# Half 0 of LN2 and expert 1's half 0 moved ahead, in an adaLN block with attention and eight experts

## The chip, the cores and the metric

The kernel runs on one Trainium2 chip, on all 8 cores. Each core computes 512 tokens by itself; no core talks to another. The metric is the device time in microseconds of the slowest core.

## The reference

The block has width D = 128, 4 x 1024 tokens, 512 keys, and 8 experts with a hidden width of 512:

```python
mod = (_silu(L0_c) @ L0_wmod).reshape(L0_c.shape[0], 6, 1, -1)
sa, ca, ga, sb, cb, gb = ...
ga = (2 * (ga >= 0) - 1) * jnp.maximum(jnp.abs(ga), 0.25)
gb = (2 * (gb >= 0) - 1) * jnp.maximum(jnp.abs(gb), 0.25)
h = _layernorm(x) * (1 + ca) + sa
x = x + ga * attention(h, k, v)      # softmax(h k^T * scale) v, scale from h[:, ::step]
h = _layernorm(x) * (1 + cb) + sb
x = x + gb * ffn(h)                  # 8 dense GELU experts, weighted by a softmax over the top 2 logits
```

## The kernel before, in words

Everything is float32. A core holds its 512 tokens as four tiles of 128 (TT = 4); tiles 0 and 1 are half 0, tiles 2 and 3 are half 1 (`half(h)`, 256 columns each in transposed form).

Each engine has one queue whose order is written out by hand, with semaphores between the queues. There is no planner. The stages are these.

- *Front.* GpSimd makes the identity, TensorE does `FILL_START` products of the identity with itself (`fill`, L258), which compute nothing that is used. Then come the product for shift and scale (L274), the transpose of the scaling rows, `FILL_KEYS` fills, the transposes of the normalized input (L264), those of the scaled keys, the product for the attention gate ga (L289) and those for the second shift and scale and the gate gb (L292).
- *Attention.* `scores(t)` (L301) writes one PSUM bank for each tile; VectorE takes the maximum (`maxima`, L613); ScalarE takes exponentials (`exps`, L464); TensorE transposes them (`turn_probs`) and ScalarE copies them out (`probs_T`, L469); `sums(t)` (L319) multiplies by vg, the values times ga (L633). `sums(0)` also waits for the copy of the second shift and scale (L637), which frees a PSUM bank. Between these, VectorE's `hi_w` (L619) rounds the weights of experts 0 and 1 to fp32r in four parts, and GpSimd's `split_w` (L248) computes the four remainders.
- *LN2.* VectorE adds the attention (`residual(t)`, L661), takes the statistics (L666, L670, L675); GpSimd takes the inverse root (`root(1, h)`, L238); VectorE normalizes (`normalize2(h)`, L680); TensorE transposes (`turn_input2(h)`); ScalarE applies scale and shift and rounds (`input2_T(h)`, h2hi, L486); VectorE makes the full input h2 (`full_input`, L688) and the remainder h2lo (`split_input`, L694). TensorE also transposes the residual (`turn_residual`, L344), which ScalarE copies out (x2T, L511), and does `FILL_NORM` fills between.
- *Experts.* A product by rounded operands is three: wlo x h2hi (L361), whi x h2hi (L362) and whi x h2lo (L365). `up` fills four PSUM banks, one for each chunk of 128 hidden units; chunk j of the next call waits for the GELU that reads chunk j of the call before. ScalarE takes the GELU (`gelu`, L495), then for experts 2 to 7 rounds it (`round_units`, L502); for experts 0 and 1 VectorE rounds (L723). VectorE makes the remainder (`rest_units`, L730), and `down` (L397 to L399) has three products again. Experts 0 and 1 (`EARLY = 2`) run by halves of the tokens, in the order (0, half 0), (1, 0), (0, 1), (1, 1); experts 2 to 7 run over all 512. `up_first` (L367) is expert 0's half 0: it does the products with h2hi first and those with h2lo behind them, with the transposes of half 1 between. The rounding of the weights of experts 2 to 7 is ScalarE's (`hi_w`, L448) and their remainder VectorE's (`low_w`, L747).
- *Routing.* `logits(h)` (L350) are turned into gates beside the experts. ScalarE loads its Exp table for them and then the Gelu table again (`table`, L438). The gates go through DRAM to be spread over the partitions (`gbc`), and VectorE multiplies and adds each expert's output (`gate`, `add`).

All inputs are requested at the start, on SyncE's queue and, for x, on ScalarE's. The weights of the eight experts come last.

## Time and profile before

| | us |
|---|---|
| runs shown | 82.08 and 85.42 |
| their median | 83.75 |
| the profiled execution | 81.1 |
| its span, slowest core (6) | 79.6 |
| spans of the 8 cores | 78.1 to 79.6 |
| busy on core 6: TensorE, VectorE, ScalarE, GpSimd | 66.9, 60.2, 54.1, 9.2 |

The span runs from the first to the last instruction of a core; the execution's own time is 1.5 us longer than the span of its slowest core. The granted clock is a share of TensorE's full rate of 2.4 GHz: 0.50 is 1.2 GHz. A product of float32 operands appears as two passes, so six fills are twelve instructions. Times in timelines are from the start of the span, and instructions of one kind in a row stand on one line.

### The profile page before, as it was taken

How to read it: one execution, taken by the hardware profiler on the slowest of the kernel's cores; microseconds unless marked ns; L12 is line 12 of the kernel's file. 1: busy time of each engine (PE TensorE's matmuls, PEld its weight loads, DVE VectorE, ACT ScalarE, POOL GpSimd, SP SyncE). 2: the span in 40 equal slices, each digit the busy share in tenths (PEclk: the TensorE clock that was granted, in tenths of full speed). 3: DMA queues.
4: the chain of work that ended last, by engine and by line, in shares of the span. 5: the costliest groups of instructions: out<-in, count | busy, mean ns of one | idle time of the engine just before them, and what ended most of it. 6: DMA issues, size and time to landing. Idle time of an engine off the chain costs nothing.

```text
span 79.6 us, 1487 instructions; the slowest of 8 cores (78.1 to 79.6 us)
## 1 busy us (share of the span) xinstructions
PE 66.9 (84%) x377; PEld 56.5 (71%) x377; DVE 60.2 (76%) x131; ACT 54.1 (68%) x90; POOL 9.2 (12%) x16
## 2 busy tenths in 40 slices
PE   0943999895997689999999999999999999989500
PEld 0922996255995579998999788778788887859400
DVE  0009928999877639989899847959879999879880
ACT  2501370393699479999789999999999999980000
POOL 3002700654740300000000000000000000000000
PEclk9999559999999999999999999999999999999975
DMA  0987999999600000000000299991000000000003
GB/s 0 199 144 247 296 330 317 348 323 295 243 21 0 0 4 0 0 0 0 0 12 8 50 94 181 334 371 33 0 0 0 0 4 0 0 0 0 0 0 132
DMA packets 3335, 7.93 MB, mean 100 GB/s; under 512 B 376, under 2 KB 888, under 8 KB 3328
## 3 DMA queue, kind: packets, MB, share of 16 engines
q1 hardware_dynamic: 3184, 7.58, 34.1%
q10 hardware_dynamic: 144, 0.26, 1.4%
q8 instruction: 3, 0.05, 0.3%
q14 instruction: 4, 0.03, 0.1%
HBM read 7.57 MB, written 0.28 MB: 99 GB/s over the span
## 4 chain that ended last, share of the span: by engine, by line
PE 68%; DVE 9%; issue 7%; DMA 6%; ACT 4%; DVEq 1%; ACTq 0%
PE ps L361 10%; PE ps L365 10%; PE ps L362 9%; PE ps L397 7%; PE ps L398 7%; PE ps L399 7%; DMA first_sb<-first 6%; PE ps L319 5%; PE ps L264 4%; PE ps L260 4%; PE ps L301 4%; ACT gel L495 2%; DVE vg L633 2%; DVE acc L742 2%; ACT sphi L502 1%
## 5 line engine op out<-in xcount | busy, mean ns | idle before, releaser
L730 DVE TENSOR_TENSOR splo<-gel,sphi 128x1024 fp32r<-128x1024 f32 x16 | 19.6, 1223 | 5.0 <-ACT sphi L502 4.6
L495 ACT ACTIVATE gel<-ps,late_sb 128x512 f32<-128x512 f32 (+1 forms) x40 | 21.1, 605 | 0.2 <-PE ps L365 0.2
L361 PE MATMUL ps<-h2hi,wlo 128*128 128x512 f32 (+1 forms) x40 | 14.1, 356 | 1.6 <-ACT h2hi L486 1.3
L397 PE MATMUL ps<-sphi,wlo 128*128 128x256 f32 (+1 forms) x44 | 14.9, 339 | 0.3 <-issue 0.3
L398 PE MATMUL ps<-splo,whi 128*128 128x256 f32 (+1 forms) x44 | 14.6, 333 | 0.0
L399 PE MATMUL ps<-sphi,whi 128*128 128x256 f32 (+1 forms) x44 | 14.6, 333 | 0.0
L502 ACT ACTIVATE sphi<-gel 128x1024 fp32r<-128x1024 f32 x12 | 12.7, 1061 | 2.4 <-PE ps L399 0.8
L362 PE MATMUL ps<-h2hi,whi 128*128 128x512 f32 (+1 forms) x40 | 13.8, 349 | 0.0
L365 PE MATMUL ps<-h2lo,whi 128*128 128x512 f32 (+1 forms) x40 | 13.6, 351 | 0.0
L397 PEld LDWEIGHTS ps<-sphi,wlo 128*128 128x128 f32 x44 | 8.3, 188 | 1.9 <-issue 1.0
L361 PEld LDWEIGHTS ps<-h2hi,wlo 128*128 128x128 f32 x40 | 7.5, 188 | 2.9 <-issue 1.9
L398 PEld LDWEIGHTS ps<-splo,whi 128*128 128x128 f32 x44 | 8.3, 189 | 0.9
L399 PEld LDWEIGHTS ps<-sphi,whi 128*128 128x128 f32 x44 | 8.3, 188 | 0.9
L362 PEld LDWEIGHTS ps<-h2hi,whi 128*128 128x128 f32 x40 | 7.5, 188 | 1.0
L747 DVE TENSOR_TENSOR wlo<-wraw,whi 128x512 fp32r<-128x512 f32 x12 | 8.2, 681 | 0.0
L365 PEld LDWEIGHTS ps<-h2lo,whi 128*128 128x128 f32 x40 | 7.3, 188 | 1.1
L260 PE MATMUL ps<-ident 128*128 128x128 f32 x28 | 6.0, 388 | 1.9 <-POOL ident L228 1.9
L260 PEld LDWEIGHTS ps<-ident 128*128 128x128 f32 x28 | 5.3, 288 | 1.9 <-issue 1.9
L438 ACT ACT_TABLE_LOAD x4 | 5.1, 1283 | 1.6 <-POOL ident L226 1.6
L448 ACT ACTIVATE whi<-wraw 128x1024 fp32r<-128x1024 f32 x6 | 6.2, 1045 | 0.0
L464 ACT ACTIVATE gel<-ps,nmax 128x512 f32<-128x512 f32 x4 | 2.8, 688 | 4.7 <-DVE nmax L613 4.7
L248 POOL TENSOR_TENSOR wlo<-wraw,whi 128x512 fp32r<-128x512 f32 x4 | 5.1, 1271 | 7.4 <-DVE whi L619 7.4
(96 smaller groups left out, 82.6 us busy)
## 6 DMA issues: line engine op xcount, KB each, us to landing
wraw<-w SPq DMA_DIRECT2D x8, 512.0 KB, 12.7
gbc<-gates SPq DMA_DIRECT2D x8, 256.0 KB, 7.4
late_sb<-late SPq DMA_DIRECT2D x1, 540.0 KB, 7.4
x_sb<-x ACTq DMA_DIRECT2D x1, 256.0 KB, 5.1
k_sb<-k SPq DMA_DIRECT2D x1, 256.0 KB, 5.3
out<-outT SPq DMA_DIRECT2D x2, 128.0 KB, 1.7
wm_first_sb<-wm_first SPq DMA_DIRECT2D x1, 128.0 KB, 5.0
first_sb<-first SPq DMA_DIRECT2D x1, 64.5 KB, 4.8
```

What stands on the lines that cost most here:

```text
L260: pe.matmul(to[:, 0:P], ident[:, :], ident[:, :], start=True, stop=True)
L361: pe.matmul(ps_u[j][:, c], wlo[:, e, tile(j)], h2hi[:, c], start=True, stop=False)
L362: pe.matmul(ps_u[j][:, c], whi[:, e, tile(j)], h2hi[:, c], start=False, stop=False)
L365: pe.matmul(ps_u[j][:, c], whi[:, e, tile(j)], h2lo[:, c], start=False, stop=True).then_inc(s["u_ready"], 1)
L397: pe.matmul(to[:, c], lo, sphi[:, e % 2, j, c], start=(j == 0), stop=False)
L398: pe.matmul(to[:, c], hi, splo[:, e % 2, j, c], start=False, stop=False)
L399: mm = pe.matmul(to[:, c], hi, sphi[:, e % 2, j, c], start=False, stop=(j == HC - 1))
L448: act.activation(whi[:, e, :], wraw[:, e, :], ACT.Copy).then_inc(s["w_hi_act"], 1)
L495: act.activation(gel[:, e % 2, j, c], ps_u[j][:, c], ACT.Gelu, bias=b1c[:, n:n + 1]).then_inc(s["gel_ready"], 1)
L502: act.activation(split_part(sphi, e, part), split_part(gel, e, part), ACT.Copy).then_inc(s["sp_hi_act"], 1)
L730: dve.tensor_tensor(split_part(splo, e, part), split_part(gel, e, part), split_part(sphi, e, part).bitcast(F32), ALU.subtract).then_inc(s[ ...
L747: dve.tensor_tensor(wlo[:, e, c], wraw[:, e, c], whi[:, e, c].bitcast(F32), ALU.subtract).then_inc(s["w_lo_dve"], 1)
```

## The change

The number of first fills rises from 6 to 11, and the 4 fills in LN2 go. VectorE computes the gate ga directly from PSUM in four steps instead of five, and the second scale and shift directly from PSUM, both ahead of the first maximum; the steps of gb move behind the logits. `hi_w` of VectorE moves: (0, 0) behind the second maximum, the three others behind the fourth. In LN2 the second half's reciprocals, residuals and statistics stand among the first half's steps. GpSimd's `root(1, 0)` moves ahead of `split_w(1, 1)`. On TensorE `sums(1)` moves ahead of `turn_probs(2)`, `turn_input2(0)` ahead of `turn_residual(0)`, `turn_input2(1)` from within `up_first` into the middle of `up(1, 0)`, and `logits(0)` behind it. ScalarE rounds expert 2's weights behind `input2_T(0)` and expert 3's behind the last early GELU, takes `input2_T(1)` behind the sixth GELU and copies x2T behind the eighth. VectorE's `full_input(1)` and `split_input(1)` move behind `low_w(2, 0)`.

```diff
@@ -15,7 +15,7 @@
 EPS = 1e-5
 
 
-FILL_START, FILL_KEYS, FILL_NORM = 6, 4, 4
+FILL_START, FILL_KEYS = 11, 4
 
 
 def adaln_block(nc, first, x, wm_first, k, late, w, gates, out):
@@ -149,14 +149,14 @@
         ps_o = (ps[1], ps[2], ps[3])
         NO = len(ps_o)
         ps_last = (ps_o[(E - 1) % NO], ps_o[E % NO])
-        ps_fill, ps_fill2 = ps[5], ps[7]
+        ps_fill = ps[5]
 
         first_in, x_in, wm_first_in, k_in, late_in = map(sem, ("first_in", "x_in", "wm_first_in", "k_in", "late_in"))
         w_in = [sem(f"w_in{e}") for e in range(E)]
         gbc_in = [sem(f"gbc_in{e}") for e in range(E)]
         gates_out = sem("gates_out")
         names = """zeroed ident_ready cexp c1 crec sil_ready mod_ps mod_ready mod2_ps mod2_copied mod2_step mod2_ready
-            ga_ps ga_copied ga_step ga_ready k_stat k_aggr k_var k_rstd xkh_ready kfac_ps kfac_ready ks_ready ks_ps kT_ready
+            ga_ps ga_step ga_ready k_stat k_aggr k_var k_rstd xkh_ready kfac_ps kfac_ready ks_ready ks_ps kT_ready
             vg_ready stat1 aggr1 var1 rstd1 xhat1 ht_ps ht_ready scores_ready nmax_ready exp_done pt_ps pt_ready
             av_done rinv_ready x2_done stat2 aggr2 var2 rstd2 xhat2 h2_ps h2_ready h2_hi h2_split x2T_ps
             log_ps lg_ready top_ready dlt_ready keep_ready ex_ready em_ready esum_ready einv_ready wgt_ready
@@ -247,10 +247,11 @@
                     c = slice(part * H, (part + 1) * H)
                     pool.tensor_tensor(wlo[:, e, c], wraw[:, e, c], whi[:, e, c].bitcast(F32), ALU.subtract).then_inc(s["w_lo_pool"], 1)
 
-                for e in range(2):
-                    split_w(e, 0)
-                    split_w(e, 1)
+                split_w(0, 0)
+                split_w(0, 1)
+                split_w(1, 0)
                 root(1, 0)
+                split_w(1, 1)
                 root(1, 1)
 
             @block.tensor
@@ -305,7 +306,7 @@
                     if t == 0:
                         pe.wait_ge(s["kfac_ready"], 1)
                     elif t == 1:
-                        pe.wait_ge(s["ga_copied"], 1)
+                        pe.wait_ge(s["ga_step"], 2)
                     else:
                         pe.wait_ge(s["pt_ready"], t - 1)
                     turn(ps_pt[t % 2], probs[:, t, :].rearrange("p (c n) -> p c n", c=KC)).then_inc(s["pt_ps"], 1)
@@ -314,6 +315,7 @@
                     pe.wait_ge(s["pt_ready"], t + 1)
                     if t == 0:
                         pe.wait_ge(s["vg_ready"], 1)
+                        pe.wait_ge(s["mod2_ready"], 1)
                         pe.wait_ge(s["mod2_copied"], 1)
                     for j in range(KC):
                         mm = pe.matmul(ps_av[t][:, 0:D], pt[:, t, tile(j)], vg[:, j, :], start=(j == 0), stop=(j == KC - 1))
@@ -326,8 +328,8 @@
                 scores(3)
                 turn_probs(1)
                 sums(0)
+                sums(1)
                 turn_probs(2)
-                sums(1)
                 turn_probs(3)
                 sums(2)
                 sums(3)
@@ -371,18 +373,17 @@
                     pe.wait_ge(s["x2_done"], TT)
                     for j in range(HC):
                         up_rounded(0, j, half(0))
-                    turn_input2(1)
                     pe.wait_ge(s["h2_split"], 1)
                     for j in range(HC):
                         up_rest(0, j, half(0))
 
-                def up(e, h=None):
+                def up(e, h=None, chunks=range(HC)):
 
                     c = slice(0, GT) if h is None else half(h)
                     if h is not None:
                         pe.wait_ge(s["h2_split"], h + 1)
                     wait_low(pe, e, 0)
-                    for j in range(HC):
+                    for j in chunks:
 
                         pe.wait_ge(s["gel_ready"], chunks_up_to(e, j, h) - HC)
                         up_rounded(e, j, c)
@@ -399,13 +400,14 @@
                         mm = pe.matmul(to[:, c], hi, sphi[:, e % 2, j, c], start=False, stop=(j == HC - 1))
                     return mm
 
+                turn_input2(0)
                 turn_residual(0)
-                fill(FILL_NORM, ps_fill2)
-                turn_input2(0)
                 turn_residual(1)
                 up_first()
+                up(1, 0, range(0, HB))
+                turn_input2(1)
+                up(1, 0, range(HB, HC))
                 logits(0)
-                up(1, 0)
                 up(0, 1)
                 logits(1)
                 up(1, 1)
@@ -476,8 +478,6 @@
                 exps(3)
                 probs_T(2)
                 probs_T(3)
-                hi_w(2)
-                hi_w(3)
                 table(ACT.Gelu, 1)
 
                 def input2_T(h):
@@ -507,17 +507,21 @@
                     act.activation(gbc[:, E - 1, :], gbc[:, E - 1, :], ACT.Copy, scale=mod[:, GB:GB + 1]).then_inc(s["gbc_ready"], 1)
 
                 input2_T(0)
+                hi_w(2)
+                act.wait_ge(late_in, 16)
+                for j in range(HC):
+                    gelu(0, j, 0)
+                gelu(1, 0, 0)
+                gelu(1, 1, 0)
+                input2_T(1)
+                gelu(1, 2, 0)
+                gelu(1, 3, 0)
                 act.wait_ge(s["x2T_ps"], 2)
                 act.activation(x2T[:, :], ps_x2T[:, :], ACT.Copy).then_inc(s["acc_ready"], 1)
-                act.wait_ge(late_in, 16)
-                input2_T(1)
-                gelu(0, 0, 0)
-                gelu(0, 1, 0)
-                gelu(0, 2, 0)
-                gelu(0, 3, 0)
-                for e, h in EARLY_ORDER[1:]:
+                for e in range(EARLY):
                     for j in range(HC):
-                        gelu(e, j, h)
+                        gelu(e, j, 1)
+                hi_w(3)
                 table(ACT.Exp, 0)
                 act.wait_ge(s["dlt_ready"], 1)
                 act.activation(ex[:, :, :], dlt[:, :, :], ACT.Exp).then_inc(s["ex_ready"], 1)
@@ -602,52 +606,41 @@
                 dve.tensor_copy(kT[:, :], ps_k[:, :]).then_inc(s["kT_ready"], 1)
 
                 dve.wait_ge(s["ga_ps"], 1)
-                dve.tensor_copy(ga[:, 0, :], ps_ga[:, 0:D]).then_inc(s["ga_copied"], 1)
-                dve.wait_ge(s["ga_copied"], 1)
-                dve.tensor_scalar(ga[:, 1, :], ga[:, 0, :], 0.0, 2.0, ALU.is_ge, ALU.mult).then_inc(s["ga_step"], 1)
-                dve.scalar_tensor_tensor(out=ga[:, 2, :], in0=ga[:, 0, :], scalar=-1.0, in1=ga[:, 0, :],
-                                         op0=ALU.mult, op1=ALU.max).then_inc(s["ga_step"], 1)
+                dve.tensor_scalar(ga[:, 1, :], ps_ga[:, 0:D], 0.0, 2.0, ALU.is_ge, ALU.mult).then_inc(s["ga_step"], 1)
+                dve.wait_ge(s["mod2_ps"], 1)
+                dve.tensor_copy(mod[:, SB:SB + 1], ps_mod2[:, SB:SB + 1])
+                dve.tensor_scalar(mod[:, CB:CB + 1], ps_mod2[:, CB:CB + 1], 1.0, None, ALU.add).then_inc(s["mod2_ready"], 1)
+                dve.wait_ge(s["ga_step"], 1)
+                dve.scalar_tensor_tensor(out=ga[:, 2, :], in0=ga[:, 1, :], scalar=-1.0, in1=ps_ga[:, 0:D],
+                                         op0=ALU.add, op1=ALU.mult).then_inc(s["ga_step"], 1)
+                dve.tensor_copy(gsgn[:, 1:2], ps_mod2[:, GB:GB + 1]).then_inc(s["mod2_copied"], 1)
+                dve.wait_ge(s["ga_step"], 2)
+                dve.tensor_scalar(ga[:, 2, :], ga[:, 2, :], 0.25, None, ALU.max).then_inc(s["ga_step"], 1)
 
                 def maxima(t):
                     dve.wait_ge(s["scores_ready"], t + 1)
                     dve.tensor_reduce(nmax[:, t:t + 1], ps_s[t][:, :], AX_X, ALU.max, negate=True).then_inc(s["nmax_ready"], 1)
-
 
                 def hi_w(e, part):
                     dve.wait_ge(w_in[e], 16)
                     c = slice(part * H, (part + 1) * H)
                     dve.tensor_copy(whi[:, e, c], wraw[:, e, c]).then_inc(s["w_hi_dve"], 1)
 
-                hi_w(0, 0)
                 maxima(0)
-                dve.wait_ge(s["ga_step"], 2)
-                dve.tensor_scalar(ga[:, 2, :], ga[:, 2, :], 0.25, None, ALU.max).then_inc(s["ga_step"], 1)
-                maxima(1)
                 dve.wait_ge(s["ga_step"], 3)
                 dve.scalar_tensor_tensor(out=ga[:, 0, :], in0=ga[:, 1, :], scalar=-1.0, in1=ga[:, 2, :],
                                          op0=ALU.add, op1=ALU.mult).then_inc(s["ga_ready"], 1)
-                hi_w(0, 1)
+                maxima(1)
+                hi_w(0, 0)
                 maxima(2)
                 dve.wait_ge(s["ga_ready"], 1)
                 dve.wait_ge(late_in, 16)
                 dve.tensor_tensor(vg[:, :, :], v_sb, ga[:, 0, :].unsqueeze(1).to_broadcast([P, KC, D]),
                                   ALU.mult).then_inc(s["vg_ready"], 1)
-
-                dve.wait_ge(s["mod2_ps"], 1)
-                dve.tensor_copy(mod[:, SB:GB + 1], ps_mod2[:, SB:GB + 1]).then_inc(s["mod2_copied"], 1)
+                maxima(3)
+                hi_w(0, 1)
                 hi_w(1, 0)
-                dve.wait_ge(s["mod2_copied"], 1)
-                dve.tensor_scalar(mod[:, CB:CB + 1], mod[:, CB:CB + 1], 1.0, None, ALU.add).then_inc(s["mod2_ready"], 1)
-                dve.tensor_scalar(gsgn[:, 0:1], mod[:, GB:GB + 1], 0.0, 2.0, ALU.is_ge, ALU.mult).then_inc(s["mod2_step"], 1)
-                dve.scalar_tensor_tensor(out=gsgn[:, 1:2], in0=mod[:, GB:GB + 1], scalar=-1.0, in1=mod[:, GB:GB + 1],
-                                         op0=ALU.mult, op1=ALU.max).then_inc(s["mod2_step"], 1)
-                maxima(3)
                 hi_w(1, 1)
-                dve.wait_ge(s["mod2_step"], 2)
-                dve.tensor_scalar(gsgn[:, 1:2], gsgn[:, 1:2], 0.25, None, ALU.max).then_inc(s["mod2_step"], 1)
-                dve.wait_ge(s["mod2_step"], 3)
-                dve.scalar_tensor_tensor(out=mod[:, GB:GB + 1], in0=gsgn[:, 0:1], scalar=-1.0, in1=gsgn[:, 1:2],
-                                         op0=ALU.add, op1=ALU.mult).then_inc(s["mod2_ready"], 1)
 
 
                 def inverses(h):
@@ -684,7 +677,7 @@
 
                 def full_input(h):
                     dve.wait_ge(s["h2_hi"], h + 1)
-                    dve.wait_ge(s["mod2_ready"], 2)
+                    dve.wait_ge(s["mod2_ready"], 1)
                     dve.tensor_scalar(h2[:, half(h)], ps_h2[h][:, 0:HALF], mod[:, CB:CB + 1], mod[:, SB:SB + 1],
                                       ALU.mult, ALU.add).then_inc(s["h2_ready"], 1)
 
@@ -696,26 +689,24 @@
 
                 inverses(0)
                 residual(0)
-                inverses(1)
+                statistics2(0)
                 residual(1)
-                statistics2(0)
                 statistics2(1)
                 aggregate2(0)
                 aggregate2(1)
                 variances2(0)
+                inverses(1)
                 residual(2)
+                normalize2(0)
                 statistics2(2)
-                normalize2(0)
                 residual(3)
                 statistics2(3)
+                full_input(0)
                 aggregate2(2)
                 aggregate2(3)
                 variances2(1)
-                full_input(0)
+                split_input(0)
                 normalize2(1)
-                split_input(0)
-                full_input(1)
-                split_input(1)
 
 
                 def round_units(e, part):
@@ -747,6 +738,8 @@
                     dve.tensor_tensor(wlo[:, e, c], wraw[:, e, c], whi[:, e, c].bitcast(F32), ALU.subtract).then_inc(s["w_lo_dve"], 1)
 
                 low_w(2, 0)
+                full_input(1)
+                split_input(1)
                 round_units(0, 0)
                 rest_units(0, 0)
                 round_units(1, 0)
@@ -764,12 +757,22 @@
                                   ALU.subtract).then_inc(s["dlt_ready"], 1)
                 dve.tensor_tensor(keep[:, :, :], lg[:, :, :], top[:, :, 1:2].to_broadcast([P, TT, E]),
                                   ALU.is_ge).then_inc(s["keep_ready"], 1)
+                dve.wait_ge(s["mod2_copied"], 1)
+                dve.tensor_scalar(gsgn[:, 0:1], gsgn[:, 1:2], 0.0, 2.0, ALU.is_ge, ALU.mult).then_inc(s["mod2_step"], 1)
                 round_units(0, 1)
+                dve.wait_ge(s["mod2_step"], 1)
+                dve.scalar_tensor_tensor(out=gsgn[:, 1:2], in0=gsgn[:, 0:1], scalar=-1.0, in1=gsgn[:, 1:2],
+                                         op0=ALU.add, op1=ALU.mult).then_inc(s["mod2_step"], 1)
                 rest_units(0, 1)
+                dve.wait_ge(s["mod2_step"], 2)
+                dve.tensor_scalar(gsgn[:, 1:2], gsgn[:, 1:2], 0.25, None, ALU.max).then_inc(s["mod2_step"], 1)
                 dve.wait_ge(s["ex_ready"], 1)
                 dve.wait_ge(s["keep_ready"], 1)
                 dve.tensor_tensor(em[:, :, :], ex[:, :, :], keep[:, :, :], ALU.mult).then_inc(s["em_ready"], 1)
                 round_units(1, 1)
+                dve.wait_ge(s["mod2_step"], 3)
+                dve.scalar_tensor_tensor(out=mod[:, GB:GB + 1], in0=gsgn[:, 0:1], scalar=-1.0, in1=gsgn[:, 1:2],
+                                         op0=ALU.add, op1=ALU.mult).then_inc(s["mod2_ready"], 1)
                 dve.wait_ge(s["em_ready"], 1)
                 dve.tensor_reduce(esum[:, :], em[:, :, :], AX_X, ALU.add).then_inc(s["esum_ready"], 1)
                 dve.wait_ge(s["esum_ready"], 1)
```

## Rows read from the trace of the kernel before

**Rows 1.** Spans and mean granted TensorE clock of the two slowest cores.
```profile
core 6: 79.6 us, clock 0.960
core 7: 79.3 us, clock 0.961
```

**Rows 2.** TensorE's timeline, core 6: start us, us, what.
```profile
1.94 2.90 PE L260 MATMUL ps<-ident 128*128 128x128 f32 x12 [1.94 <-POOL ident L228]
7.13 0.68 PE L274 MATMUL ps<-sil,wm_first_sb 128*128 128x128 f32 x4 [2.30 <-DVE sil L554]
...
8.24 2.02 PE L260 MATMUL ps<-ident 128*128 128x128 f32 x8
...
12.89 2.81 PE L301 MATMUL ps<-kT,ht 128*128 128x512 f32 x6 [0.16 <-DVE kT L602]
...
18.78 1.13 PE L319 MATMUL ps<-vg,gel 128*128 128x128 f32 x8 [0.93 <-DVE mod L637]
...
26.59 0.35 PE L361 MATMUL ps<-h2hi,wlo 128*128 128x256 f32 x1 [1.29 <-ACT h2hi L486]
...
29.35 0.36 PE L361 MATMUL ps<-h2hi,wlo 128*128 128x256 f32 x1 [0.35 <-ACT gel L495]
...
30.87 0.30 PE L361 MATMUL ps<-h2hi,wlo 128*128 128x256 f32 x1
...
34.05 0.28 PE L365 MATMUL ps<-h2lo,whi 128*128 128x256 f32 x1
```

**Rows 3.** The same view of core 7, fills and scores.
```profile
6.28 1.16 PE L260 MATMUL ps<-ident 128*128 128x128 f32 x8
...
11.36 4.52 PE L301 MATMUL ps<-kT,ht 128*128 128x512 f32 x6
```

**Rows 4.** Stretches, cores 6 and 7: length; busy TensorE, loads, VectorE, ScalarE, GpSimd; clock; DMA.
```profile
8.30:11.70 3.40, 3.40 (x17) 3.22 (x17) 1.88 (x10) 2.18 (x6) 1.30 (x2) 0.50 1.00 311
...
11.70:15.20 3.50, 3.50 (x5) 1.33 (x4) 1.66 (x5) 0.78 (x2) 1.26 (x1) 0.51 1.01 328
```

**Rows 5.** VectorE's timeline, core 6.
```profile
17.02 1.50 DVE L633 TENSOR_TENSOR vg<-late_sb,ga 128x512 f32<-128x512 f32 x1
...
19.64 1.04 DVE L619 CAST whi<-wraw 128x512 fp32r<-128x512 f32 x1
...
20.96 0.17 DVE L656 RECIPROCAL rinv<-rsum 128x2 f32<-128x2 f32 x1
...
23.40 0.29 DVE L666 BATCH_NORM_STATS2 st<-x_sb 128x6 f32<-128x128 f32 x1
23.88 0.60 DVE L680 TENSOR_SCALAR xh<-x_sb,mv,rstd 128x128 f32<-128x128 f32 x2 [0.19 <-POOL rstd L238]
...
27.38 0.42 DVE L694 TENSOR_TENSOR h2lo<-h,h2hi 128x256 fp32r<-128x256 f32 x1
29.01 0.55 DVE L688 TENSOR_SCALAR h<-ps,mod 128x256 f32<-128x256 f32 x1 [1.22 <-ACT h2hi L486]
29.73 0.42 DVE L694 TENSOR_TENSOR h2lo<-h,h2hi 128x256 fp32r<-128x256 f32 x1 [0.17 <-DVE h L688]
```

**Rows 6.** ScalarE's timeline, core 6.
```profile
22.27 1.99 ACT L448 ACTIVATE whi<-wraw 128x1024 fp32r<-128x1024 f32 x2
...
25.68 0.55 ACT L486 ACTIVATE h2hi<-ps,mod 128x256 fp32r<-128x256 f32 x1
...
28.74 4.49 ACT L495 ACTIVATE gel<-ps,late_sb 128x256 f32<-128x256 f32 x12
...
40.07 1.06 ACT L502 ACTIVATE sphi<-gel 128x1024 fp32r<-128x1024 f32 x1 [0.79 <-PE ps L399]
```

**Rows 7.** GpSimd's timeline, core 6.
```profile
16.71 1.27 POOL L248 TENSOR_TENSOR wlo<-wraw,whi 128x512 fp32r<-128x512 f32 x1 [1.42 <-DVE whi L619]
19.14 1.27 POOL L248 TENSOR_TENSOR wlo<-wraw,whi 128x512 fp32r<-128x512 f32 x1 [1.16 <-DVE whi L619]
...
23.08 0.69 POOL L238 TENSOR_TENSOR rstd<-veps,mhalf 128x2 f32<-128x2 f32 x1 [0.92 <-DVE veps L675]
```

## The prediction

> **What bounds the kernel now.** I read the spans of the cores first. Core 6 sets the time: 79.6 us of span inside an execution of 81.1 us, so 1.5 us lie around it. Core 7 is next with 79.3 us, and both show a mean granted clock near 0.96 [rows 1]. Then the timeline of TensorE on core 6 [rows 2]. The scores begin at 12.89 us (call this A), the first sums at 18.78, the first expert product at 26.59 (A+13.70; I call this moment U), the second expert's half 0 at 29.35, half 1 at 30.87, and the last early product starts at 34.05 and lies close to A+21.3. From 29.35 to the end of the experts nothing else is idle on TensorE, so whatever shifts A+21.3 shifts the end. ScalarE is the second reader: at 40.07 it waits 0.79 us for TensorE (row of sphi), and after that its timeline has no wait for another engine up to the last rounding [rows 6]. Once it starts late there, it ends late. The kernel has two bounds that run at one rate, and neither has spare time to give back.
>
> The slow cores are slow in front. Core 6 runs at a granted clock of 0.50 from 8.3 to 11.7 us [rows 4], after TensorE stood idle from 4.84 (1.94+2.90) to 7.13: its four key fills take 2.02 us, on core 7 the same take 1.16 [rows 2, 3]. Core 7 falls later: 0.51 from 11.7 to 15.2 us [rows 4], and its first scores take 4.52 us where core 6 needs 2.81 [rows 2, 3].
>
> **The change part by part**, in times of core 6.
>
> *11 fills.* Six fills are 12 passes in 2.90 us, 0.24 each, at the lower of the two rates (1.2 GHz) [rows 2]. Eleven are 22 passes: 5.3 us at that rate, to 7.2; less if the clock rises on the way, for a pass at 2.4 GHz is 0.11-0.15 (1.16/8) [rows 3]. On core 6 the modulation product comes at 7.13 anyway, so nothing waits; on a core whose sil is ready at 5.2 the fills delay it, but there the scores wait for the late DMA. The gain is at most the 0.86 us of the key fills plus the slower transposes, say 1.0, on core 6. Core 7 stands only 0.3 behind [rows 1] and its fall comes from a later lull that these fills do not touch. So the slowest core gains 0.3 to 1.0: I take -0.6; the bounds are -1.7 (both falls go away, 4.52-2.81) and 0.
>
> *gate and modulation steps.* The ga and shift/scale steps move to before the first maximum, where VectorE waits for the scores. hi_w(0,0) goes behind the second maximum. vg then lies where it does now, behind one rounding and one maximum, and it meets the same obstacle. vg takes 1.50 us from 17.02, and GpSimd's split runs from 16.71 to 17.98: vg ends 0.54 us after GpSimd [rows 5, 7]. The rounding at 19.64 takes 1.04 us beside the split of 19.14 to 20.41; a free one takes about 0.4. So vg gains only 0.5 (no second rounding ahead). The first sums move from A+5.9 to A+5.4.
>
> The Trainium skill, SBUF — State Buffer, section "Who interferes with whom", says that VectorE and GpSimd share a port pair that one instruction holds for its whole length, by order of issue. The trace agrees: 1.50 and 1.04 us above.
>
> *LN2 of half 0.* Before, the reciprocals start at 20.96 (A+8.07) and the normalized half 0 is there at 23.88+0.60=24.48, 3.52 us later [rows 5]. After, three roundings stand behind the last maximum instead of one (ga's last step and vg moved up). Maximum 3 ends near A+5.8, roundings follow at 5.7, 6.0 and 6.4. GpSimd starts a split about 0.2 after a rounding ends (as 19.14 stands to its source), near A+6.3: a tie with the third rounding. If VectorE wins, the reciprocals start at A+6.7; if GpSimd wins, at A+7.9. The new order puts one statistics (0.29, [rows 5]) and a wait of its own between the residuals: 3.9 instead of 3.5 (bounds 3.5 and 4.0). Second meeting: GpSimd's queue is now root(1,0), then split_w(1,1) with its input long ready. The split starts as the root ends, and normalize2(0), which wakes 0.1 later for the same root (23.08+0.69 to 23.88 [rows 5, 7]), finds GpSimd reading: +1.2 us (a split is 1.27). One of the two meetings is lost in my forecast: xhat2 of half 0 at A+11.8 either way. From there to U it was 26.59-24.48=2.11; the activation of h2hi stood behind two roundings (1.99 us) and the table load until 25.68 [rows 6]. Those are gone: transpose 0.6, h2hi 0.56, 0.35 to TensorE: 1.6. U is at A+13.4, -0.3 against A+13.70 (bounds A+12.3 and A+14.6).
>
> *Expert 1's half 0 first.* This is the part that costs. From the end of h2hi(0) to the end of h2lo(0) it is 27.80-26.24=1.56 [rows 5, 6], so expert 0's rest starts at U+1.45, and its first GELU at U+1.9, 0.25 earlier than now. GELUs of half width go at 4.49/12=0.374 [rows 6]. The second h2hi now stands behind six of them: it starts at U+1.9+2.24=U+4.15 and ends at 4.7. VectorE's full input (0.55), its own wait (0.17) and h2lo (0.42) follow as at 29.01 and 29.73 [rows 5], 0.17 behind: U+6.0. TensorE can start half 1 of expert 0 at U+6.2; now it does so at 30.87=U+4.28. It has run out of work by then: expert 1's half 0, paced by the GELUs, the transposes and the logits end near U+4.5, so 1.7 us stand idle. The eight chunks and logits behind it take 3.3 as now. The end of the early products moves from U+7.6 to U+9.5: **+1.9** (bounds +1.4, if the GELUs start 0.5 earlier, and +2.2).
>
> *Roundings of experts 2 and 3.* hi_w(2), 1.0, hides behind h2hi(0), in the 2 us in which ScalarE waits for the first product. hi_w(3), 1.0, comes before the Exp table. ScalarE has 0.79 us free ahead of 40.07, which of the 1.0 hides about 0.65 with its own latency; **+0.3** (0 to +1.0) stays, for nothing behind it waits.
>
> *The norm fills.* Four fills between the residual transposes go. They cost 0 to 0.1, as xhat2 came at their end. But they also kept TensorE busy. After the last sums (A+10.3) TensorE now has three pairs of transposes, some 0.7 us of 3.1, until U. On core 6 an idle 2.3 us in front was followed by the fall to 0.50 [rows 2, 4]. Eight cores get this lull, and the slowest counts. If the clock falls, the eight rounded passes take 1.9 instead of 0.95 (half hidden by the wait for h2lo), and the GELUs start some 0.6 later, with 0.3 from the next chunks: **+0.9** (0 to +1.7, the cost of core 7's fall). I hold it more likely than not and take it.
>
> Sum: -0.6-0.3+1.9+0.3+0.9=**+2.2 us**: 83.3 against the profiled 81.1. The runs shown are 82.08 and 85.42, median 83.75; on the lower one the sum gives 84.3, on the median 85.95. I forecast between them, 85.1 us.
>
> **Rivals.**
> 1. *No fall of the clock, one meeting with GpSimd*: +1.3, within 2% (83.75+1.3=85.0). For it: the lull at 24.9 to 26.6 now costs no core its clock.
> 2. *VectorE wins both meetings*: U at A+12.3, or 12.4 if the root queues behind a split: another -1.0. With the clock kept +0.3, with it lost +1.2: 84.1 to 84.9. Against it: the split is ahead of the normalization in GpSimd's queue.
> 3. *GpSimd wins both*: U at A+14.6, +1.2 on top: +3.4 with the clock, 87.1. It needs GpSimd's start within 0.1 us at the tie of A+6.3.
> 4. *The other side: faster.* All eight cores keep 2.4 GHz from the eleven fills to the experts, which takes away both front falls (-1.7), VectorE wins the meetings (U -1.3), and the loss behind U stays +2.2 at most +1.4+0: -1.7 or a little more, 82.0. One mechanism decides: whether the longer first fills carry the clock over the late DMA's lull. Core 7's fall after a busy start speaks against it.
>
> **How the numbers follow.** The forecast 0.38, rival 1 0.25, rival 2 0.17, rival 3 0.10, rival 4 0.10. Over 2% (1.7 us of 83.75, about what a measurement can tell) slower: the forecast's 0.38 less 0.04 for its lower edge, rival 3's 0.10, and 0.03 of rival 1: 0.47. Faster 0.10. Within 0.43. Range 81.8 to 88.0: rival 4 below, rival 3 with the upper bound of the gap above; the forecast alone 84.0 to 86.3.
>
> **What would show it.** The first expert product at 13.4 us behind the scores; a normalization of half 0 or a third rounding that takes 1 us more than its length, beside a split; TensorE idle some 1.7 us before expert 0's half 1, ended by VectorE's h2lo; ScalarE without a wait at the rounding of expert 2; a granted clock of 0.5 on some cores around U. I am wrong if half 1 of expert 0 starts less than 5.5 us after the first product, or if the front alone gains over 1.5 us on the slowest core.

## The result and the profile after

The changed kernel is slower. Its runs have a median of 83.42 us (82.59 to 84.48), those of the kernel before, measured beside it, 82.2 us (80.44 to 85.64). The ratio of the two is 1.032, with a 95% interval of 1.023 to 1.041, or some 2.6 us. It is more than the 1.2 us between the medians, because all ratios here leave out the executions that ran long, and of the ten of the kernel before that leaves two (80.44 and 80.46 us). The profiled execution took 82.97 us, against 81.1. The forecast was +2.2 us, and 85.1 us for the time (range 81.8 to 88.0). The direction held, and the size lies between the two readings; of the terms, one part of the sum came out with the wrong sign and one had a larger price in another place.

The spans and granted clocks of four of the eight cores:

```profile
core 0: 81.2 us, clock 0.982
...
core 2: 81.1 us, clock 0.972
core 3: 81.4 us, clock 0.975
...
core 5: 80.3 us, clock 0.982
```

The spread in front is gone: no core is 1 us behind all others. Core 3 is the slowest, core 5 the fastest. TensorE's timeline on core 3 (start, length, what, in brackets the idle time ahead and its end):

```profile
11.47 2.82 PE L302 MATMUL ps<-kT,ht 128*128 128x512 f32 x6
...
16.94 2.02 PE L321 MATMUL ps<-vg,gel 128*128 128x128 f32 x16 [0.52 <-DVE vg L638]
...
24.03 0.41 PE L265 MATMUL ps<-ident,xh 128*128 128x128 f32 x2 [1.76 <-DVE xh L673]
...
25.51 0.36 PE L363 MATMUL ps<-h2hi,wlo 128*128 128x256 f32 x1 [0.62 <-ACT h2hi L486]
...
30.53 0.51 PE L352 MATMUL ps<-late_sb,h 128*128 128x8 f32 x4
32.47 0.36 PE L363 MATMUL ps<-h2hi,wlo 128*128 128x256 f32 x1 [1.43 <-DVE h2lo L687]
```

The same on core 6, which kept its clock, first product of expert 0 and first product of its half 1:

```profile
25.30 0.36 PE L363 MATMUL ps<-h2hi,wlo 128*128 128x256 f32 x1 [0.62 <-ACT h2hi L486]
...
31.55 0.35 PE L363 MATMUL ps<-h2hi,wlo 128*128 128x256 f32 x1 [1.58 <-DVE h2lo L687]
```

Scores at 11.47, first sums 5.47 us later, first product 14.04 us later [rows 2: 5.89 and 13.70]. The line to look at is the last: half 1 of expert 0 starts 6.96 us behind the first product on core 3 and 6.25 on core 6, after 1.4 to 1.6 us of idle TensorE that VectorE's h2lo ends. Before it was 4.28 [rows 2]. VectorE, core 3:

```profile
17.11 2.16 DVE L627 CAST whi<-wraw 128x512 fp32r<-128x512 f32 x3
19.19 0.15 DVE L649 RECIPROCAL rinv<-rsum 128x2 f32<-128x2 f32 x1
...
22.43 1.45 DVE L673 TENSOR_SCALAR xh<-x_sb,mv,rstd 128x128 f32<-128x128 f32 x2 [0.32 <-POOL rstd L238]
...
27.38 0.60 DVE L673 TENSOR_SCALAR xh<-x_sb,mv,rstd 128x128 f32<-128x128 f32 x2 [0.66 <-POOL rstd L238]
...
30.96 0.54 DVE L681 TENSOR_SCALAR h<-ps,mod 128x256 f32<-128x256 f32 x1 [2.38 <-ACT h2hi L486]
31.68 0.43 DVE L687 TENSOR_TENSOR h2lo<-h,h2hi 128x256 fp32r<-128x256 f32 x1 [0.17 <-DVE h L681]
```

GpSimd, core 3:

```profile
17.73 2.67 POOL L248 TENSOR_TENSOR wlo<-wraw,whi 128x512 fp32r<-128x512 f32 x2 [1.69 <-DVE whi L627]
21.63 0.69 POOL L238 TENSOR_TENSOR rstd<-veps,mhalf 128x2 f32<-128x2 f32 x1 [1.23 <-DVE veps L668]
22.28 1.26 POOL L248 TENSOR_TENSOR wlo<-wraw,whi 128x512 fp32r<-128x512 f32 x1
26.44 0.83 POOL L238 TENSOR_TENSOR rstd<-veps,mhalf 128x2 f32<-128x2 f32 x1 [2.90 <-DVE veps L668]
```

Read the two together. The three roundings of 17.11 take 2.16 us, where three free ones would take some 1.1; the first of two splits runs from 17.73 to about 19.0, and the reciprocals start at 19.19. The normalization of half 0 takes 1.45 us instead of 0.60 [rows 5], beside the split of 22.28 that starts as the root ends. VectorE lost both of the meetings that the prediction describes, not one of the two.

ScalarE, core 3: h2hi of half 0, the rounding of expert 2's weights behind it, h2hi of half 1, and the first rounding of expert 2's GELUs.

```profile
24.59 0.56 ACT L486 ACTIVATE h2hi<-ps,mod 128x256 fp32r<-128x256 f32 x1 [2.49 <-PE ps L265]
25.05 1.05 ACT L450 ACTIVATE whi<-wraw 128x1024 fp32r<-128x1024 f32 x1
...
30.23 0.56 ACT L486 ACTIVATE h2hi<-ps,mod 128x256 fp32r<-128x256 f32 x1
...
41.95 1.06 ACT L502 ACTIVATE sphi<-gel 128x1024 fp32r<-128x1024 f32 x1
```

The last row has no wait in front; before, ScalarE had waited 0.79 us there for TensorE [rows 6]. The granted clock of core 3 in two stretches (length, TensorE's busy time and instructions, clock, DMA share, GB/s):

```profile
26.20:29.60 3.40, 3.33 (x16) 0.50 0.01 2
29.60:36.00 6.40, 4.97 (x43) 1.00 0.00 0
```

Cores 2 and 3 fell to 0.50 shortly after the first product, the other six did not.

Five distances, taken from the timelines of each core, carry the comparison. The first down product is the first instruction of `down` on TensorE; the rounding is ScalarE's first of expert 2's GELUs.

| us | before, core 6 | before, all | after, core 3 | after, clock kept |
|---|---|---|---|---|
| scores start | 12.89 | 10.99-12.89 | 11.47 | 11.00-11.90 |
| to reciprocals | 8.07 | 8.06-9.18 | 7.72 | 7.71-7.73 |
| to first product | 13.70 | 13.70-14.81 | 14.04 | 14.03-14.05 |
| first product to first down | 7.57 | 7.57-7.61 | 10.27 | 9.57-9.61 |
| down to rounding | 5.91 | 5.91-5.93 | 6.17 | 6.17 |
| rounding to end of span | 39.5 | 39.5-39.7 | 39.5 | 39.5-39.6 |

From profile to profile: -1.42 in front, +0.34 to the first product, +2.70 behind it (2.0 of them on every core), +0.26 at the rounding: +1.9, which is 82.97-81.1. On cores that keep their clock the distances hardly vary, in the changed kernel by 0.05 us, so an edit of a few tenths can be read in them when the time of the slowest core can't show it.

The two distances ahead of the first product are less even in the kernel before. On its cores 1 to 4, whose clock did not fall, the first product came 14.11 to 14.31 us behind the scores, not 13.70. They start their scores early, and `hi_w(0, 0)`, which stands ahead of the first maximum there, waits 0.35 to 0.58 us for its weights. VectorE on core 3 of the kernel before:

```profile
12.34 0.43 DVE L619 CAST whi<-wraw 128x512 fp32r<-128x512 f32 x1 [0.58 <-DMA wraw<-w]
```

The change moved this rounding behind the second maximum. Against those cores the changed kernel's 14.04 is 0.1 to 0.3 us less, against cores 0, 5 and 6 it is 0.34 more. The early cores do not set the time, so the 0.34 is what counts.

### The profile page after: what moved, and what is told of

The parts are those of the page before. It is cut to its first block, busy times and chain, and to the rows that moved or that the text cites. A ratio compares the mean times of both kernels' runs of the same rounds, so it can differ in the third digit from the quotient of the medians.

```text
span 81.4 us, 1495 instructions; the slowest of 8 cores (80.3 to 81.4 us)
## 1 busy us (share of the span) xinstructions
PE 68.0 (84%) x379; PEld 56.9 (70%) x379; DVE 61.4 (75%) x131; ACT 54.6 (67%) x90; POOL 9.4 (11%) x16
## 3 DMA queue, kind: packets, MB, share of 16 engines
HBM read 7.57 MB, written 0.28 MB: 96 GB/s over the span
## 4 chain that ended last, share of the span: by engine, by line
PE 57%; DVE 10%; DMA 10%; issue 9%; ACT 5%; SPq 2%; DVEq 1%; POOL 1%; ACTq 0%; POOLq 0%
PE ps L363 10%; PE ps L367 10%; DMA late_sb<-late 10%; PE ps L364 9%; PE ps L398 7%; PE ps L400 7%; PE ps L399 7%; PE ps L302 3%; DVE whi L627 3%; ACT gel L495 2%; DVE acc L733 2%; ACT h2hi L486 1%; ACT sphi L502 1%; PE ps L265 1%; ACT gel L466 1%
## 5 line engine op out<-in xcount | busy, mean ns | idle before, releaser
L363 PE MATMUL ps<-h2hi,wlo 128*128 128x512 f32 (+1 forms) x40 | 14.7, 370 | 2.1 <-DVE h2lo L687 1.4
L399 PE MATMUL ps<-splo,whi 128*128 128x256 f32 (+1 forms) x44 | 14.6, 332 | 0.0
L364 PE MATMUL ps<-h2hi,whi 128*128 128x512 f32 (+1 forms) x40 | 14.3, 361 | 0.0
L367 PE MATMUL ps<-h2lo,whi 128*128 128x512 f32 (+1 forms) x40 | 14.3, 373 | 0.0
L367 PEld LDWEIGHTS ps<-h2lo,whi 128*128 128x128 f32 x40 | 8.0, 208 | 1.2 <-issue 0.2
L364 PEld LDWEIGHTS ps<-h2hi,whi 128*128 128x128 f32 x40 | 8.0, 200 | 1.0
```

Of the source, the lines that this page charges most:

```text
L363: pe.matmul(ps_u[j][:, c], wlo[:, e, tile(j)], h2hi[:, c], start=True, stop=False)
L364: pe.matmul(ps_u[j][:, c], whi[:, e, tile(j)], h2hi[:, c], start=False, stop=False)
L367: pe.matmul(ps_u[j][:, c], whi[:, e, tile(j)], h2lo[:, c], start=False, stop=True).then_inc(s["u_ready"], 1)
L399: pe.matmul(to[:, c], hi, splo[:, e % 2, j, c], start=False, stop=False)
```

## The experiments

The same distances for every run (cores that kept their clock behind the scores). A fall is a stretch at a granted clock of about 0.5. The first lull is TensorE's idle time between the last sums and the first product, the second that ahead of expert 0's half 1. The column of falls has how many of the eight cores fell there in the profiled execution, and the time that it cost each; falls in front are not counted. Ratios are to the kernel before, run beside each; where there is none, the times stand as they are. The changed kernel was not run again beside its variants, so a difference of up to 0.01 from its 1.032 is not shown by the ratios: the intervals overlap.

| run | to recipr. | to first product | to first down | to rounding | falls | time, ratio to before |
|---|---|---|---|---|---|---|
| changed | 7.72 | 14.04 | 9.60 | 6.17 | 2, +0.6 | 1.032 |
| split behind roots | 7.73 | 13.19 | 9.75 | 6.17 | 4, +1.5 | median 83.58 beside 80.26 |
| both waits removed | 6.30 | 12.49 | 9.60 | 6.17 | 5, +1.5 | median 82.68 beside 80.26 |
| third rounding alone | 6.30 | 13.02 | 9.60 | 6.17 | 7, +1.5 | 83.16 and 84.10 beside 80.41 |
| half 1 after 3 GELUs | 7.72 | 14.04 | 9.32 | 6.17 | 2, +0.7 | 1.031 |
| fills in first lull | 7.72 | 14.05 | 9.60 | 6.17 | 3, +1.5 | 1.039 |
| fills in both lulls | 7.73 | 14.06 | 9.60 | 6.17 | none | 1.027 |
| experts' order back | 7.72 | 14.04 | 8.05 | 6.18 | 3, +2.1 | 1.029 |
| expert 3 beside 2 | 7.72 | 14.04 | 9.60 | 5.92 | 2, +0.6 | one run, 82.48 beside 80.41 |
| six first fills | 7.73 | 14.04 | 9.60 | 6.17 | 4, +0.6 | 1.040 |
| before, 11 fills | 8.07 | 13.70 | 7.69 | 5.92 | none | 0.997 |
| both parts | 6.30 | 12.50 | 8.14 | 6.67 | none | 0.9965 |
| both parts, mended | 6.30 | 12.50 | 8.17 | 5.92 | none | 0.990 |

**Is it GpSimd's split that holds the normalization?**

```diff
                 root(1, 0)
-                split_w(1, 1)
                 root(1, 1)
+                split_w(1, 1)
```

> The changed kernel with GpSimd's split_w(1, 1) behind both roots. If GpSimd's split holds the normalization of half 0 (theory of the port): the two normalizations together take 0.60 us instead of 1.45, the first expert product comes at 13.2 us behind the scores instead of 14.04, and the time falls by 0.85 us, ratio to before 1.02. If the 1.45 us have another cause (the wait for the root, a slow form): the normalization stays at 1.45 and the time does not move.

Measured: the rounding stretch, the normalization of half 0 and that of half 1, VectorE on core 1:

```profile
17.11 2.17 DVE L627 CAST whi<-wraw 128x512 fp32r<-128x512 f32 x3
...
22.44 0.60 DVE L673 TENSOR_SCALAR xh<-x_sb,mv,rstd 128x128 f32<-128x128 f32 x2 [0.32 <-POOL rstd L238]
...
26.56 1.48 DVE L673 TENSOR_SCALAR xh<-x_sb,mv,rstd 128x128 f32<-128x128 f32 x2 [0.66 <-POOL rstd L238]
```

0.60 instead of 1.45, and the first product 13.19 us behind the scores: the distance fell by the 0.85 expected. The split now meets the normalization of half 1 (1.48), and the first down product comes 0.15 later behind the first product. The time did not fall. Its median was 83.58 us beside 80.26: four cores fell to 0.5 between 30 and 35 us and lost 1.5 us there. The port theory holds for the distance; the expected time was wrong, for the clock took it back.

**And the third rounding?** As above, and

```diff
                 hi_w(1, 0)
-                hi_w(1, 1)
...
                 normalize2(1)
+                hi_w(1, 1)
```

> As the run before, and VectorE's rounding hi_w(1, 1) moved from ahead of the reciprocals to behind normalize2(1). If the third rounding waits for GpSimd's split (port): the reciprocals start at 6.8 us behind the scores instead of 7.72, the first expert product at 12.2 to 12.5, and the time is 1.5 to 1.8 us below the changed kernel, ratio to before 1.01. If the roundings take their time for another reason, only one rounding's 0.4 us goes: ratio 1.015 or more. ScalarE or the sums of tiles 2 and 3 may be late next, which would hold the first product at 13 or more.

VectorE, core 5: the two roundings left, the reciprocals, the residual of tile 2, the normalization.

```profile
16.58 0.75 DVE L627 CAST whi<-wraw 128x512 fp32r<-128x512 f32 x2
17.25 0.15 DVE L648 RECIPROCAL rinv<-rsum 128x2 f32<-128x2 f32 x1
...
20.95 0.35 DVE L653 SCALAR_TENSOR_TENSOR x_sb<-ps,rinv,x_sb 128x128 f32<-128x128 f32 x1 [0.98 <-PE ps L321]
21.21 0.59 DVE L672 TENSOR_SCALAR xh<-x_sb,mv,rstd 128x128 f32<-128x128 f32 x2
```

The two roundings take 0.75, and the reciprocals start at 6.30 us behind the scores, 1.42 earlier; of that, one free rounding is some 0.35, and the rest was the wait. The first product is at 12.49, in the span expected, but near its end. Of the 2.27 us that the two waits give (1.42 and 0.85) only 1.55 reach it: `residual(2)`, which stands ahead of `normalize2(0)`, now waits 0.98 us for TensorE's sums of tile 2 and holds half 0 with it. An order with the normalization ahead of that residual was not run. The median is 82.68 beside 80.26, as five cores fell. Core 5, with its clock kept, ended at 78.7 us, 1.6 before core 5 of the changed kernel.

A later run took the third rounding away alone, behind variances2(0), with GpSimd's order of the changed kernel:

```diff
-                hi_w(1, 1)
...
                 variances2(0)
+                hi_w(1, 1)
                 inverses(1)
```

> The changed kernel with VectorE's hi_w(1, 1) behind variances2(0) instead of ahead of the reciprocals; GpSimd's order stays, so split_w(1, 1) still stands right behind root(1, 0). If both waits are for GpSimd's splits and each stands for itself: the reciprocals start at 6.3 us behind the scores instead of 7.72, the normalization still takes 1.45, and the first product comes at 13.4 to 13.7 (14.04 now, 12.49 with both waits removed), because root(1, 0) queues behind split_w(1, 0). If removing the first wait alone were enough, the first product would come at 12.6.

```profile
17.42 0.15 DVE L648 RECIPROCAL rinv<-rsum 128x2 f32<-128x2 f32 x1
...
21.39 1.13 DVE L672 TENSOR_SCALAR xh<-x_sb,mv,rstd 128x128 f32<-128x128 f32 x2
```

Reciprocals at 6.30 as expected, the normalization at 1.13 instead of 1.45 (the split had started 0.5 ahead of it), the first product at 13.02, earlier than 13.4. So the expectation that the second wait would stay whole failed. The two waits are separate, but they do not add up plainly: the residual of tile 2, which again waits for TensorE, brings VectorE to the normalization some 0.4 us after the root has ended, and less of the split is left.

**What makes half 1 late?**

```diff
-                up(1, 0, range(0, HB))
+                up(1, 0, range(0, 1))
                 turn_input2(1)
-                up(1, 0, range(HB, HC))
+                up(1, 0, range(1, HC))
...
-                for j in range(HC):
+                for j in range(HC - 1):
                     gelu(0, j, 0)
-                gelu(1, 0, 0)
-                gelu(1, 1, 0)
                 input2_T(1)
+                gelu(0, HC - 1, 0)
+                gelu(1, 0, 0)
+                gelu(1, 1, 0)
```

> The changed kernel with half 1's transposes behind one chunk of up(1, 0) instead of two, and ScalarE's input2_T(1) behind three GELUs instead of six. If the 1.4 to 1.6 us of idle TensorE ahead of expert 0's half 1 come from ScalarE's order: h2hi of half 1 starts 1.1 us earlier, expert 0's half 1 starts 5.2 us behind the first product (6.25 now on a core that keeps its clock), and the time falls by 1.0 to 1.1 us, ratio 1.018. If VectorE or GpSimd sets half 1 instead (its normalization is late), the start stays above 6 and the time moves by less than 0.3.

This expectation failed: the first down product moved by 0.28, not by 1.0, and the ratio is 1.031 (1.027 to 1.035). Core 7, ScalarE, VectorE and GpSimd:

```profile
27.59 1.21 ACT L495 ACTIVATE gel<-ps,late_sb 128x256 f32<-128x256 f32 x3 [1.23 <-PE ps L367]
29.49 0.57 ACT L486 ACTIVATE h2hi<-ps,mod 128x256 fp32r<-128x256 f32 x1 [0.70 <-PE ps L265]
```

```profile
26.39 0.17 DVE L669 TENSOR_SCALAR veps<-mv 128x2 f32<-128x2 f32 x1
...
27.64 0.60 DVE L674 TENSOR_SCALAR xh<-x_sb,mv,rstd 128x128 f32<-128x128 f32 x2 [0.66 <-POOL rstd L238]
```

```profile
26.70 0.83 POOL L238 TENSOR_TENSOR rstd<-veps,mhalf 128x2 f32<-128x2 f32 x1 [2.90 <-DVE veps L669]
```

h2hi of half 1 now stands idle 0.70 us for TensorE's transposes, and these had just got the normalization (27.64 to 28.24), which had waited for the root (26.70), which had waited for eps at 26.39. That step stands behind full_input(0), and so behind h2hi of half 0. ScalarE's order and VectorE's order are late by about the same; moving one shows the other.

So all of it was put back in one run: transposes in up_first, logits(0) ahead of expert 1, input2_T(1) ahead of the GELUs, VectorE's steps in the order before.

```diff
                 statistics2(3)
-                full_input(0)
                 aggregate2(2)
                 aggregate2(3)
                 variances2(1)
-                split_input(0)
+                full_input(0)
                 normalize2(1)
+                split_input(0)
+                full_input(1)
+                split_input(1)
...
+                input2_T(1)
+                for e in range(EARLY):
+                    for j in range(HC):
+                        gelu(e, j, 0)
...
```

> The changed kernel with the order around half 1 put back as it was before the change: half 1's transposes within expert 0's first products, logits of half 0 ahead of expert 1, input2_T(1) ahead of all GELUs, VectorE's statistics steps of half 1 ahead of full_input(0), full_input(1) and split_input(1) at once behind it. The rest of the change stays. Theory of the order: expert 0's half 1 starts 4.3 us behind the first product instead of 6.25, the first down product 7.6 instead of 9.6, no clock fall between 30 and 36 us, and the time is 2.0 us below the changed kernel or more, ratio to before 1.00 (0.995 to 1.01). If the GELUs or the products of half 0 set half 1 in any order, it stays over 5.5 and the ratio over 1.02.

On five cores the first down product came 8.05 us behind the first product, 1.55 earlier than in the changed kernel; 0.4 of the 2.0 us stayed (half 0's LN2 is further ahead of half 1's than before, and TensorE waits for half 1's normalization within up_first). These cores span 78.9 to 79.5 us. The other three fell to 0.50 from 25.8 to 32.5 us, lost 2.1, and set the time: 1.029 (1.024 to 1.034), not 1.00. The order is the cause of the distance, but how much of it is ScalarE's, VectorE's and TensorE's own was not run apart; the expected time was wrong, again by the clock.

**What does the clock cost?** First with 7 fills between sums(3) and turn_input2(0), then also with 6 between logits(0) and up(0, 1):

```diff
+                fill(7, ps[7])
                 turn_input2(0)
...
                 logits(0)
+                fill(6, ps[2])
                 up(0, 1)
```

> The changed kernel with 7 fills between the last sums and the transposes of half 0. If the lull costs the clock: no core shows a granted clock of 0.5 between 24 and 30 us (cores 2 and 3 did), and the slowest core gains up to 0.7 us; as other cores keep their clock at nearly the same span, the time falls by only 0.2 to 0.7, ratio 1.025 to 1.03. If the falls come from the later gap, they stay. The fills themselves are hidden: 1.5 us of 1.76 idle.

> The changed kernel with 7 fills between the last sums and half 0's transposes, and 6 fills between the logits of half 0 and expert 0's half 1. Theory of the clock: no core shows 0.5 in the experts, the first down product is 9.6 us behind the first product on all eight cores, the slowest core gains 0.7 to 1.5 us against the run with the first fills alone (which fell in the second lull on three cores): ratio 1.02. If the falls have another cause than idle TensorE, they stay and so does the ratio of 1.03 to 1.04. The last of the six fills may delay half 1 by 0.1.

The stretch behind the second lull, core 1, with the first fills alone (length, busy TensorE, loads, VectorE, ScalarE, GpSimd; clock, DMA share, GB/s):

```profile
32.20:35.60 3.40, 3.40 (x19) 3.40 (x18) 3.10 (x8) 2.11 (x5) 0.00 (x0) 0.51 0.02 5
```

and with both:

```profile
32.20:35.60 3.40, 3.40 (x31) 3.40 (x31) 3.15 (x4) 2.67 (x8) 0.00 (x0) 1.00 0.02 5
```

The first fills did away with the falls near the first product, and gave worse ones: three cores fell behind the second lull, at 1.55 us each, where a fall near the first product costs 0.55 to 0.7. Ratio 1.039 (1.036 to 1.043), where 1.025 to 1.03 was expected: no gain, and by the point estimates a loss against the changed kernel's 1.032 (1.023 to 1.041). With both fills no core falls, all eight need 9.56 to 9.61 us to the first down product, and the ratio is 1.027 (1.024 to 1.030), where 1.02 was expected. No other distance moved, so what took the falls away is the work put into TensorE's idle time. The forecast charged the clock in one lull and left out the dearer one: a fall near the first product costs 0.6, in the kernels where it came later 1.5. Three executions of the changed kernel, of 84.28 to 84.48 us, have one core 1.8 to 2.1 us behind the median core at a lower mean clock, which fits a late fall; no trace of them was kept.

**The front.** Eleven first fills in the kernel before, and six in the changed one:

```diff
-FILL_START, FILL_KEYS, FILL_NORM = 6, 4, 4
+FILL_START, FILL_KEYS, FILL_NORM = 11, 4, 4
```

> The kernel before with 11 first fills instead of 6, nothing else. Theory: no core falls to 0.5 ahead of the scores as core 6 did; the scores start at 11.0 to 11.9 us on all cores; the slowest core gains up to 1.0 us where a core had fallen, none where not: ratio 0.99 to 1.00. If the fills only delay the modulation product, the scores start later on all cores and the ratio is 1.01.

> The changed kernel with 6 first fills instead of 11, nothing else. Theory: some core falls to 0.5 ahead of the scores in some executions and starts them up to 1.5 us later (12.9 in the kernel before), others start at 10.9 to 11.8 as with 11 fills; the slowest core loses 0 to 1.0 us: ratio 1.03 to 1.045. If the fills delay the front of most cores, they start 0.3 earlier and the ratio falls below 1.03.

The kernel before with 11 fills: 0.997 (0.993 to 1.000); scores at 10.9 to 11.7 us, no fall in front. The changed one with 6: 1.040 (1.033 to 1.047), and in its profile core 6 ran at 0.50 from 11.2 to 17.8 us and ended at 84.2. Both ratios lie in the range expected, but neither shows a gain: the first interval reaches 1.000, and 1.040 overlaps the changed kernel's 1.032 (1.023 to 1.041). The fills take away the fall of core 6's kind, ahead of the scores. They don't forbid one within the scores: it came from 11.8 to 15.2 us on core 5 of the run with three GELUs, whose slowest core it made, and on core 0 of the last run below.

The single executions show more than the ratios. The kernel before, with six fills, took over 81.5 us in 9 of 37 executions beside these experiments; in 8 of the 9 one core ended over 2 us behind the median core at a mean granted clock of 0.998 to 1.000, so by something else than a recorded fall. In none of the 67 executions of kernels with 11 first fills did a core end that far behind at such a clock. No trace of such an execution was kept, and what the fills change there stays open.

**ScalarE's later rounding.**

```diff
                 input2_T(0)
                 hi_w(2)
+                hi_w(3)
...
-                hi_w(3)
                 table(ACT.Exp, 0)
```

> The changed kernel with ScalarE's rounding of expert 3 directly behind that of expert 2, where ScalarE waits for the first product. If the later rounding is what holds the rounding of expert 2 (6.17 us behind the first down product, 5.92 in the kernel before): 5.92 here and the end 0.25 us earlier. If TensorE's down product sets it, it stays at 6.17. The first GELU is ready 2.2 us behind the end of h2hi, the two roundings take 2.0: the distance from the first product to the first down product stays at 9.6.

ScalarE, core 6:

```profile
40.59 1.06 ACT L502 ACTIVATE sphi<-gel 128x1024 fp32r<-128x1024 f32 x1 [0.84 <-PE ps L400]
```

5.92 as expected, and the wait for TensorE is back (0.84). All of the 0.25 is hi_w(3); hi_w(2) costs nothing. The distance to the first down product stayed at 9.60, as expected.

**A version of both.** The LN2 of half 0 with both waits for GpSimd removed, the experts' order back, expert 2's rounding ahead of the Gelu table and expert 3's behind x2T, 2 fills while TensorE waits for h2hi.

```diff
                 probs_T(3)
+                hi_w(2)
                 table(ACT.Gelu, 1)
...
                 act.activation(x2T[:, :], ps_x2T[:, :], ACT.Copy).then_inc(s["acc_ready"], 1)
+                hi_w(3)
                 input2_T(1)
...
                 turn_residual(1)
+                fill(2, ps[7])
                 up_first()
```

> Attention and LN2 of half 0 as in the changed kernel with both waits for GpSimd removed, the experts' order as before the change, expert 2's rounding ahead of the Gelu table, expert 3's behind x2T, 2 fills while TensorE waits for h2hi. Theory: first product 12.5 us behind the scores, first down product 7.6 behind that, ScalarE's rounding of expert 2 5.9 behind that, no clock fall: the end lies 1.6 us before that of a core of the kernel before that starts its scores at the same time, ratio 0.975 to 0.985. If the roundings on ScalarE delay h2hi of half 0 or half 1, 0.3 to 1.0 of it is lost: ratio 0.99.

Ratio 0.9965 (0.994 to 0.999), where 0.975 to 0.985 was expected: the first product at 12.50 as expected, the first down product at 8.14 instead of 7.6 and the rounding at 6.67 instead of 5.9, both late. VectorE's first rounding of GELUs and GpSimd's last split, core 4:

```profile
28.36 1.79 DVE L713 CAST sphi<-gel 128x1024 fp32r<-128x1024 f32 x1
```

```profile
28.05 1.55 POOL L248 TENSOR_TENSOR wlo<-wraw,whi 128x512 fp32r<-128x512 f32 x1 [3.95 <-DVE whi L624]
```

This is a third meeting, made by putting hi_w(1, 1) behind split_input(1): 1.79 us instead of 0.69, on a VectorE that is full from there on. With that mended, the run below:

```diff
                 full_input(0)
-                normalize2(1)
                 split_input(0)
+                normalize2(1)
+                hi_w(1, 1)
                 full_input(1)
                 split_input(1)
-                hi_w(1, 1)
...
+                gelu(0, 0, 0)
                 input2_T(1)
```

with half 1's transposes behind up_first's rest.

> The run of both parts with three orders mended. VectorE's hi_w(1, 1) goes from behind split_input(1) to behind normalize2(1), where VectorE waited 1.2 us, so that GpSimd's last split no longer runs into the rounding of expert 0 (1.79 us instead of 0.69 there); split_input(0) goes ahead of normalize2(1); half 1's transposes go behind expert 0's rest, and the first GELU ahead of input2_T(1). Theory of the port and of the order: the rounding takes 0.69, the first down product comes 7.6 us behind the first product (8.14), ScalarE's rounding of expert 2 5.9 to 6.0 behind that (6.67), and the slowest core ends 1.0 to 1.3 us earlier: ratio to before 0.98 to 0.985. If VectorE's chain is full anyway, the first down product stays at 8.1 and the ratio near 0.995.

VectorE, core 4:

```profile
28.43 0.69 DVE L715 CAST sphi<-gel 128x1024 fp32r<-128x1024 f32 x1
```

The rounding takes 0.69 and the distance to ScalarE's rounding is 5.92, as the port theory has it. The first down product stayed at 8.17, so the other two orders gave nothing. ScalarE on the same core shows what holds it:

```profile
26.04 0.56 ACT L487 ACTIVATE h2hi<-ps,mod 128x256 fp32r<-128x256 f32 x1 [0.56 <-PE ps L265]
26.50 4.11 ACT L496 ACTIVATE gel<-ps,late_sb 128x256 f32<-128x256 f32 x11
```

After the first GELU it waits 0.56 us for half 1's transposes, and the other 11 GELUs then run without a gap from 26.50, 3.06 us behind the first product; in the kernel before all twelve run from 28.74 [rows 6], 2.15 behind it. Half 0 came earlier, half 1 did not come earlier by as much.

The ratio is 0.990 (0.987 to 0.993), less than the 0.98 hoped for, but this version is 1% faster than the kernel before. Core 0 of its profiled execution, ahead of and in the scores:

```profile
11.80:15.20 3.40, 3.40 (x5) 1.39 (x5) 1.67 (x7) 0.78 (x2) 0.00 (x0) 0.51 0.98 330
```

That core ended at 79.3 us, the other seven at 76.7 to 77.9. This execution took 80.80 us, the other six 79.08 to 79.54: a fall in front, which no edit here prevents, made the longest one.

## Why the prediction was right, and where it was not

*The front, -0.6.* The profiles alone say -1.42, for the profiled execution of before had its rare fall and that of after had none. Over more executions the ratios give 0.3% (before) and 0.8% (changed), 0.2 to 0.7 us, neither clear of zero. What the forecast said of the falls holds: core 6's kind goes, core 7's stays. The size is not settled.

*LN2 of half 0, -0.3.* Wrong sign: +0.34 on the core compared. The step that failed is "One of the two meetings is lost". Both were, on all eight cores: the third rounding (reciprocals at 7.72; the forecast had 6.7 if it is won, 7.9 if it is lost) and the normalization (1.45 for 0.60). The mechanism was rival 3's, given one chance in ten, with the first product at A+14.6 there and A+14.04 measured: the lost normalization cost 0.85, not the 1.2 of a whole split. Removing them gave 0.85 and, with the third rounding moved, 1.55 in all; the rest of the 2.27 went into the wait for the sums of tile 2, which no term of the prediction has.

The Trainium skill, SBUF — State Buffer, section "Who interferes with whom", has the first to issue keep the pair for its whole instruction. The trace agrees at the tie too: two free roundings take 0.75 us (the run with both waits removed), so the third would start near 17.8, GpSimd's split started at 17.73, and VectorE waited.

*Expert 1's half 0 first, +1.9.* Measured +2.0 on each core that kept its clock (9.60-7.60); half 1 starts at 6.25 for a forecast 6.2, the idle time is 1.4 to 1.6 for 1.7. The size was right, the cause half told: the prediction named ScalarE's order alone, and the run with three GELUs showed that VectorE's order, with eps of half 1 behind full_input(0), is late by nearly as much.

*The roundings, +0.3.* Measured +0.25, and it is hi_w(3), as said.

*The clock, +0.9.* It was there, but mis-sized and mis-placed. On two cores of the profiled execution it cost 0.6 near the first product. The second lull, that of +1.9, was not seen as a danger to the clock, and a fall behind it costs 1.5. With all falls filled away the ratio goes from 1.032 to 1.027, about 0.4 us, with intervals that overlap.

*The sum.* +2.2 for some 2.6, and that is in part luck: the front and LN2 came out some 0.4 and 0.6 us dearer than forecast, the clock some 0.5 cheaper. The terms without the clock and with equal fronts can be checked in two kernels whose profiled executions have no fall and which ran beside each other: both lulls filled, 1.027, over the kernel before with 11 fills, 0.997, is 1.031 or 2.5 us; their distances say 0.36+1.91+0.25=2.5.

*The time, 85.1.* It is 1.7 us above the median of 83.42. The forecast added its +2.2 to a base of about 82.9, taken from two runs of 82.08 and 85.42 us; the ten of the kernel before have a median of 82.2, and the two medians lie 1.2 apart.

What stays open is which cores fall. Kernels with the same two lulls had falls on 2 to 7 cores of the profiled execution, in the one lull or the other. That idle TensorE brings them is shown by the two fills; why a core falls in this execution and not in the next was not settled.
